# Softmax attention: projections, key maxima and attention of each layer in one program, with the maxima of two head pairs between the projection products

### What is the reference?

```python
q = (x @ Wq).reshape(B, T, 16, 8).transpose(0, 2, 1, 3)
k = (x @ Wk).reshape(B, T, 16, 8).transpose(0, 2, 1, 3)
v = (x @ Wv).reshape(B, T, 16, 64).transpose(0, 2, 1, 3)
scores = jnp.einsum('bhqd,bhkd->bhqk', q, k) / scale
scores = jnp.where(causal, jnp.asarray(-jnp.inf, scores.dtype), scores)
attn = jax.nn.softmax(scores, axis=-1)
out = jnp.einsum('bhqk,bhkd->bhqd', attn, v).transpose(0, 2, 1, 3).reshape(B, T, 1024)
x = x_in + out @ Wo                      # x is the layer norm of x_in
```

### Which lines change?

One program takes the place of two in each attention. The chunk loop is written out; normalised input, transposed input, parts and V have two buffers, and every projection product takes the next of four banks. ScalarE now applies the norm, and GpSimd computes both remainders of the bf16 split. V of the first batch is written straight to where the attention reads it. The maxima of head pairs 0 and 1 are computed between the projection products of chunks 4 to 7; pair 2 moves into the first group of rounds, which now has three pairs (54 units) instead of two (36). q and k of the first batch are loaded pair by pair from chunk 1 on. The two maxima are sent and fetched by the SyncE queue. The first group of rounds still waits for both.

```diff
-    LEAD = 3
+    FIRST, AHEAD = 2, 3
...
-                turn(0)
-                pe.wait_ge(loaded, NLOAD * 16)
-                loop(pe, NCH, chunk)
...
+        parts = m.sb("parts", [P, 2, 2, 3, CHUNK], BF16)
+        hT = stage
+        qk = probs[:, NPB - 1, :].rearrange("p (n x t) -> p n x t", n=2, x=2)
+        if WIDE:
+            vout = [probs[:, 0:2, :].rearrange("p n (h t) -> p (n h) t", t=TPC * DV).rearrange("p h (t e) -> p h t e", e=DV),
+                    work[:, :, :, :, :].rearrange("p a b v (h t) -> p (a b v h) t", t=TPC * DV).rearrange("p h (t e) -> p h t e", e=DV)]
...
+        psR, psT = banks[2:6], banks[6]
...
+        def owner(n):
+            if n < 2:
+                return "act"
+            return "dve" if not WIDE or n % 2 else "act"
...
+        def project_in(pe, k, n):
+            p = k * NPR + n
+            bank = psR[p % 4]
+            if n == 0:
+                pe.wait_ge(hT_ready, k + 1)
+            if p >= 4:
+                k0, n0 = divmod(p - 4, NPR)
+                pe.wait_ge(taken[owner(n0)], taken_by(owner(n0), k0, n0) + 1)
+            if n < 2:
+                last = nc.tensor.matmul(bank[:, :], (wq, wk)[n][:, :], hT[:, k % 2, :], start=True, stop=True)
+            elif WIDE:
+                j, vb = divmod(n - 2, VB)
+                last = nc.tensor.matmul(bank[:, 0:VW], hT[:, k % 2, j * P:(j + 1) * P], wv[:, vb * VW:(vb + 1) * VW], start=True, stop=True)
+            else:
+                for j in range(TPC):
+                    last = nc.tensor.matmul(bank[:, j * P:(j + 1) * P], hT[:, k % 2, j * P:(j + 1) * P], wv[:, :], start=True, stop=True)
+            last.then_inc(product, 1)
...
+        def first_rest(pool, k):
+            pool.wait_ge(part1, k + 1)
+            nc.gpsimd.tensor_tensor(qk[:, k % 2, :, :], qk[:, k % 2, :, :], parts[:, k % 2, :, 0, :], ALU.subtract).then_inc(rest1, 1)
...
+        def take_v(name, k, n):
...
+            if k < CPB:
+                dst = vs[:, heads, k * TPC + j, :]
+            else:
+                dst = vout[k % 2][:, heads, j, :]
+                if k >= CPB + 2:
+                    eng.wait_ge(v_sent[k % 2], 16 * (k // 2 - 1))
...
+        FRONT = {4: 10, 5: 10, 6: 10, 7: 6} if WIDE else {4: 6, 5: 9, 6: 9, 7: 12}
...
+        TURN, SECOND = (3, 6) if WIDE else (2, 2)
+        LOADS = {1: 0, 2: 1, 4: 2, 5: 3}
...
+            if t == 0:
+                units = [unit for pair in range(FIRST, AHEAD + 2) for unit in pair_units(pair)]
+                return units[sum(M_FIRST[:r]):sum(M_FIRST[:r + 1])]
...
+        M_FIRST = [5, 3, 5, 5, 6, 6, 6, 7, 4, 7]
...
+                for k in range(NCH - 1):
+                    send_qk(sp, k)
+                    if WIDE and k >= CPB:
+                        send_v(sp, k)
+                    if k == CPB - 1:
+                        for n in range(2):
+                            sp.wait_ge(qk_sent[n], 16 * QKS)
+                    if k in LOADS:
+                        load_qk(sp, 0, LOADS[k])
+                for pair in range(FIRST):
+                    send_maxima(sp, pair)
+                    fetch_maxima(sp, pair)
+                send_qk(sp, NCH - 1)
                 if WIDE:
-                    sp.wait_ge(v_sent, 16 * (NCH + 2))
...
+                for k in range(NCH):
+                    if k + 2 < NCH:
+                        shift(dve, k + 2)
+                    if k + 3 < NCH:
+                        statistics(dve, k + 3)
+                    for n in range(NPR):
+                        if owner(n) == "dve":
+                            take_v("dve", k, n)
+                        if front_turned(k, n) is not None:
+                            split_maxima(dve, front_turned(k, n))
+                        for unit in front_units(k, n):
+                            maximum(dve, *unit)
+                        if front_turned(k, n + 1) is not None:
+                            join_maxima(dve, front_turned(k, n + 1))
...
+                for k in range(NCH):
+                    for n in range(NPR):
+                        if n < 2:
+                            take_qk(act, k, n)
+                        elif owner(n) == "act":
+                            take_v("act", k, n)
+                        if n == 1:
+                            first_part(act, k)
+                            if k + 2 < NCH:
+                                normed(act, k + 2)
+                        if n == TURN and k + 1 < NCH:
+                            copy_hT(act, k + 1)
+                        if n == SECOND:
+                            second_part(act, k)
                 exps(act, 0)
...
-                pe.wait_ge(mask_made, 6)
-                for pair in range(LEAD):
-                    for unit in pair_units(pair):
-                        max_scores(pe, *unit)
-                    turn_maxima(pe, pair)
+                turn(pe, 0)
+                pe.wait_ge(loaded, NLOAD * 16)
+                for k in range(NCH):
+                    for n in range(NPR):
+                        project_in(pe, k, n)
+                        if n == TURN and k + 1 < NCH:
+                            turn(pe, k + 1)
+                        if front_turned(k, n) is not None:
+                            turn_maxima(pe, front_turned(k, n))
+                        units = front_units(k, n)
+                        if k == min(FRONT) and n == 0:
+                            pe.wait_ge(mask_made, 6)
+                        for unit in units:
+                            max_scores(pe, *unit)
+                if front_turned(NCH, 0) is not None:
+                    turn_maxima(pe, front_turned(NCH, 0))
+                for e in ("act", "dve"):
+                    pe.wait_ge(taken[e], taken_by(e, NCH, 0))
+                pe.wait_ge(ks_set, 16)
                 for n in range(UNITS[0]):
```

More of the change, by code:

```diff
@@ L1262, in group_attention @@
[L1262 to L1278, removed]
@@ L1540, in group_attention, with load_qk @@
         PACKS = 16 if WIDE else 16 * (GROUP + 1)
+        def load_qk(sp, b, pair):
+            for hd in (2 * pair, 2 * pair + 1):
+                toks, rows = slice(b * L, (b + 1) * L), slice(hd * DK, (hd + 1) * DK)
+                sp.dma_start(qs[0:9 * DK, hd, :], q_dram[rows, :, toks].rearrange("f r t -> (f r) t").unsqueeze(0).to_broadcast([3, 3 * DK, L])).then_inc(qk_in[pair], 16)
+                sp.dma_start(ks[0:9 * DK, hd, :], k_dram[hd, :, :, toks].rearrange("r f t -> (r f) t").unsqueeze(1).to_broadcast([3 * DK, 3, L])).then_inc(qk_in[pair], 16)
@@ new lines, in group_attention, with taken_by, statistics @@
+        tiles = lambda k: slice(k * TPC, (k + 1) * TPC)
+        def owner(n):
+            if n < 2:
+                return "act"
+            return "dve" if not WIDE or n % 2 else "act"
+        OWN = {e: [n for n in range(NPR) if owner(n) == e] for e in ("act", "dve")}
+        def taken_by(e, k, n):
+            return k * len(OWN[e]) + sum(o < n for o in OWN[e])
+        def statistics(dve, k):
+            for t in range(k * TPC, (k + 1) * TPC):
+                last = dve.bn_stats(stats[:, t, :], X[:, t, :])
+            last.then_inc(stats_ready, 1)
+            dve.wait_ge(stats_ready, k + 1)
+            dve.memset(hold[:, :], 0.0)
+            for t in range(k * TPC, (k + 1) * TPC):
+                last = dve.bn_aggr(mv[:, t, :], stats[:, t, :])
+            last.then_inc(mv_ready, 1)
+            dve.wait_ge(mv_ready, k + 1)
+            dve.tensor_scalar(var[:, tiles(k)], mv[:, tiles(k), 1], EPS, None, ALU.add).then_inc(var_ready, 1)
@@ new lines, in turn, with copy_hT @@
+        def turn(pe, k):
+            pe.wait_ge(h_ready, k + 1)
+            if k:
+                pe.wait_ge(hT_ready, k)
+            for j in range(TPC):
+                last = nc.tensor.transpose(psT[:, j * P:(j + 1) * P], h[:, k % 2, j, :], ident[:, :])
+            last.then_inc(turned, 1)
+        def copy_hT(act, k):
+            act.wait_ge(turned, k + 1)
+            if k >= 2:
+                act.wait_ge(product, (k - 1) * NPR)
+            nc.scalar.copy(hT[:, k % 2, :], psT[:, :]).then_inc(hT_ready, 1)
@@ new lines, in take_qk @@
+        def take_qk(act, k, n):
+            act.wait_ge(product, k * NPR + n + 1)
+            if n == 0 and k >= 2:
+                act.wait_ge(part3, k - 1)
+            dst, src = qk[:, k % 2, n, :], psR[(k * NPR + n) % 4][:, :]
+            if w.biases and n == 0:
+                last = nc.scalar.activation(dst, src, ACT.Identity, bias=qbias[:, 0:1], scale=qscale[:, 0:1])
+            elif w.biases:
+                last = nc.scalar.activation(dst, src, ACT.Identity, bias=bk[:, 0:1])
+            elif n == 0:
+                last = nc.scalar.activation(dst, src, ACT.Copy, scale=float(np.float32(DK ** -0.5)))
+            else:
+                last = nc.scalar.copy(dst, src)
+            last.then_inc(taken["act"], 1)
@@ new lines, in send_qk, with send_v @@
+        def send_qk(sp, k):
```

(75 more changed lines are left out.)

370 lines of the change are left out of this document (149 added, 221 removed).

### Where does the old version spend its time?

How to read it: one execution, slowest core, us unless ns; L and a number is a source line. 1 busy time by engine, 2 the same in 40 slices (tenths; PEclk the granted TensorE clock), 3 DMA queues, 4 the chain that set the end, 5 groups by cost and what they waited for, 6 DMA issues and landing times. The chain is left out here.

```text
span 2914.0 us, 38274 instructions
## 1 busy us (share of the span) xinstructions
PE 2514.1 (86%) x14090; PEld 1247.6 (43%) x14196; DVE 1402.5 (48%) x3039; ACT 1158.8 (40%) x2132; POOL 383.1 (13%) x386
## 2 busy tenths in 40 slices
PE   5885677999999999995546999964999999979998
PEld 3664432344444443434524455532344444435554
DVE  4864346555555555523165211144777777611110
ACT  2314241444444444444201333322466666643332
POOL 3646320000000000003422000022000000000000
PEclk9985896999999999996767999986799999989999
DMA  1004284112122121003120000014011111000001
GB/s 39 1 0 131 83 267 151 47 55 80 56 61 73 56 76 56 24 24 125 43 85 0 0 0 0 0 40 117 23 48 47 44 54 53 7 12 0 0 0 29
DMA packets 132148, 146.36 MB, mean 50 GB/s; under 512 B 32134, under 2 KB 87267, under 8 KB 131229
## 3 DMA queue, kind: packets, MB, share of 16 engines
q1 hardware_dynamic: 126876, 139.54, 15.7%
q0 software_dynamic: 5120, 4.78, 0.6%
HBM read 98.46 MB, written 45.19 MB: 49 GB/s over the span
## 5 line engine op out<-in xcount | busy, mean ns | idle before, releaser
L1606 DVE TENSOR_REDUCE smaa_table<-bank 128x4 f32<-128x512 f32 x576 | 377.7, 688 | 361.8 <-PE bank L1588 277.3
L1674 ACT ACTIVATE smaa_probs<-bank 128x512 f32<-128x512 f32 x576 | 323.9, 598 | 513.7 <-PE bank L1664 367.5
L1606 DVE TENSOR_REDUCE smba_table<-bank 128x4 f32<-128x512 f32 x576 | 369.8, 688 | 113.3 <-PE bank L1588 85.3
L1674 ACT ACTIVATE smba_probs<-bank 128x512 f32<-128x512 f32 x576 | 315.8, 600 | 205.9 <-PE bank L1664 143.4
L1690 PE MATMUL bank<-smaa_probs,smaa_vs 128*64 128x512 f32 (+3 forms) x1536 | 319.0, 508 | 4.3
L1588 PE MATMUL bank<-smbo_ks,smbo_qs 84*128 84x512 bf16 (+2 forms) x896 | 242.1, 321 | 31.7 <-PEq L1321 21.1
L1588 PE MATMUL bank<-smao_ks,smao_qs 72*128 72x512 bf16 (+2 forms) x896 | 240.5, 319 | 10.2 <-PEq L1321 5.0
L208 ACT ACTIVATE ffn_act<-bank,g_sh 128x512 f32<-128x512 f32 x128 | 87.9, 687 | 387.7 <-PE bank L263 387.7
L162 DVE SCALAR_TENSOR_TENSOR ffn_act<-bank,g_s,ffn_gate 128x512 f32<-128x512 f32 x64 | 48.0, 751 | 402.9 <-ACT ffn_gate L200 383.3
L1661 PE MATMUL bank<-smao_qs,smao_ks 74*128 74x512 bf16 (+3 forms) x768 | 232.5, 332 | 4.3 <-DMA smao_qs<-sma_m 2.1
L1661 PE MATMUL bank<-smbo_qs,smbo_ks 86*128 86x512 bf16 (+3 forms) x768 | 230.9, 331 | 4.6 <-ACT smba_probs L1674 2.7
(11 more groups left out here) (265 smaller groups left out, 3519.1 us busy)
## 6 DMA issues: line engine op xcount, KB each, us to landing
sma_v<-smap_vout SPq DMA_DIRECT2D x8, 2048.0 KB, 8.6
smaa_vs<-sma_v SPq DMA_DIRECT2D x16, 1024.0 KB, 10.3
smaa_spread<-sma_r SPq DMA_DIRECT2D x64, 256.0 KB
smao_qs<-sma_q SPq DMA_DIRECT2D x64, 144.0 KB
smao_ks<-sma_k SPq DMA_DIRECT2D x64, 144.0 KB
smbo_qs<-smb_q SPq DMA_DIRECT2D x64, 144.0 KB
smbo_ks<-smb_k SPq DMA_DIRECT2D x64, 144.0 KB
moe_wi<-in_L_ffn_wi_dram SPq DMA_DIRECT2D x16, 256.0 KB, 6.0
```

What stands on the lines that cost most here:

```text
L1606: nc.vector.tensor_reduce(out, src, AX.X, ALU.max).then_inc(m_taken, 1)
L1674: nc.scalar.activation(probs[:, g % NPB, n * 512:(n + 1) * 512], psS[(first_unit(g) + n) % NS][:, :], ACT.Exp).then_inc(p_ready, 1)
```

### What were the times without the change?

| | before |
|---|---|
| time, median of three | 2914.2 us |
| profiled execution, its own time | 2915.74 us |
| its span | 2914.0 us |
| TensorE (PE) busy | 2514.1 us, 86% |
| VectorE (DVE) busy | 1402.5 us, 48% |
| ScalarE (ACT) busy | 1158.8 us, 40% |
| GpSimd (POOL) busy | 383.1 us, 13% |
| TensorE clock granted, mean | 0.91 of full |

### What happened to the run time?

Run time went down by 3.5%.

The changed kernel takes 2811.32 us, median of four runs (2806.6 to 2814.22), against 2915.3 us (2909.48 to 2917.59) for the kernel before beside it, here the median of four runs where the 2914.2 us of the page before are that of three: a ratio of 0.9645 (95% interval 0.9623 to 0.9666), 104 us less. Its profiled execution has its own time of 2808.73 us and a span of 2807.0 us.

What follows compares the result with a forecast made beforehand. The prediction took the two attention fronts to wait on one chain and the rounds behind them to be filled by TensorE. Savings of 46 + 75 - 14 = 107 us gave 2810 us, range 2780 to 2855.

Steps and rivals of the forecast that it cites:

- the fronts of the two attentions: Start of sma and smb, where everything waits for one chain: the change acts there, saving 46 and 75 us.
- sma front: First attention, projections and maxima before the rounds: 106 us expected instead of 152, 46 saved.
- TensorE's work at full clock: In sma's front, 88 us by scaling busy time up to 480 us; less the third pair, the front's lower bound.
- The start: Beginning of sma's front: about 7 us added to TensorE's work.
- Losses to engines meeting in order and to the DMA queues: In sma's front: some 12 us added; the queues moved 230 GB/s there already.
- Sending and fetching the last maximum: End of sma's front: 5 us added to TensorE's work.
- smb front: Second attention, before its rounds: two buffers bring 12 + 24 + 35 + 5 = 76 us instead of 151, 75 saved.
- the chain of conversions: In smb's front, through three engines: sets the 9.37 us chunk; two buffers bring about 6, 8 or 9 with maxima.
- The third pair, moved into rounds that TensorE bounds: Maxima of the third pair, moved from the fronts into the rounds: costs about 7 us in each attention.
- The sum: Whole kernel: 46 + 75 - 14 = 107 us saved, predicted as 2810 us.
- Slower, if the DMA queues stalled every chunk and the clock fell: Rival starting in sma: fronts keep their length, moved pair paid on top, about 2930 us; chance of slower 0.03.

### Why was the prediction right, and where it was off?

The prediction was 2810 us, and 2811.32 us was measured. The main cause is as it said: the fronts of the two attentions (from the first statistics to the first Exp), where one chain kept all engines waiting, became shorter, and the rounds behind them, which TensorE fills, did not. By the traces the fronts went from 154.0 + 148.3 to 101.3 + 73.9 us, 127.1 less. The largest single part is the overlap of the maxima with the projection products: with the maxima put back behind the products, and nothing else changed, the kernel took 2848.7 us, 37.4 more. The second buffer for q, k and their bf16 parts is worth 25.2 us (2836.6 with one buffer), V of the first batch written in place 12.3 us (2823.6 through memory). All three undone gave 2889.7 us, 78.4 more than the changed kernel, which is 104 us faster than the one before.

**sma front, 106 us forecast instead of 152; 101.3 measured, for 154.0.** Right in mechanism, 6.7 us more gained than the 46 forecast, with two terms off in opposite directions. The bound was TensorE's work at full clock, 88 us less the third pair, and the trace has it there: 45.05 of 49 us busy in chunks 4 to 7 at a clock of 1.00. By the busy times and clocks of the rows the work was about 84 us, for some 82 in the sum; the 88 were read up to 480 us, before the third pair was done, so taking a whole pair off them was a little too much. The start, set at 7 us, took 8.7. Losses to engines meeting in order and to the DMA queues were set at 12 us and hardly came: from the first copy of q out of a bank to the last split of a maximum into bf16 parts TensorE was busy for 81.4 of 82.7 us, at a clock of 0.98. Sending and fetching the last maximum was set at 5 us and took 10: the last split was at 426.14 us, the first Exp at 436.1. One line of VectorE's timeline, then those of the SyncE queue (issue time, time until issued), then one of TensorE's:

```profile
426.14 0.28 DVE L1615 SCALAR_TENSOR_TENSOR sma_mparts<-bank,sma_mparts 16x128 bf16<-16x128 f32 x1
...
418.59 0.56 SPq L1494 DMA_DIRECT2D sma_v<-sma_probs  x1
419.20 6.09 SPq L1622 DMA_DIRECT2D sma_m<-sma_mparts  x1
430.42 0.26 SPq L1630 DMA_DIRECT2D sma_qs<-sma_m  x1
430.73 0.33 SPq L1622 DMA_DIRECT2D sma_m<-sma_mparts  x1
432.14 0.24 SPq L1630 DMA_DIRECT2D sma_qs<-sma_m  x1
...
433.72 0.59 PE L1651 MATMUL bank<-sma_qs,sma_ks 74*128 74x512 bf16 x1 [5.36 <-DMA sma_qs<-sma_m]
```

The maximum of pair 0 was split by 404.6 us, but its place in the queue's list is behind the sends of chunk 6. Its issue began at 419.20, right behind 2 MB of V, and took 11.2 us to land; the V ahead of it took 11.6 from 418.59, so the two landed within 0.2 us. That of pair 1, with nothing large ahead, took 1.4 us from 430.73, but had to wait for pair 0's round trip, for both are in one queue. Another 1.28 us ahead of the first Exp, beginning at 434.77, are a load of ScalarE's function table, which the kernel before did not have there. In smb, without V, the last split was 4.0 us before the first Exp.

**smb front, 76 us forecast instead of 151; 73.9 measured, for 148.3.** Right, term by term: 8.7 us of start for the 12 forecast, 26.5 for 24 in the four chunks without maxima, 34.9 for 35 from there to the end of the last split, 3.8 for 5 from there to the first Exp. The 151 us for the old front end with the fetch of the third pair's maximum at 2069.98 us, for which the first Exp, at 2067.8, did not wait. That the chain of conversions set the old 9.37 us was borne out by the kernel with one buffer for q, k and their parts: 10.2 us a chunk without maxima and 10.2 to 10.6 with them.

**The third pair, moved into rounds that TensorE bounds, 7 us in each attention. This is the term that was mis-sized.** It measured 13.7 us in sma (11.4 to 12.0 in the five other kernels that have the pair there) and 11.4 in smb, 25.1 for 14. The forecast counted only TensorE's work at full clock. The first groups got 8.1 and 7.7 us more TensorE busy time; times the granted clock (0.90 for 0.94 in sma, 0.96 for 0.94 in smb) that is 5.2 and 8.1 us at full clock, so the 7 us were fair for the work itself, and in sma a lower clock came on top. They also got 3.9 and 3.8 us more idle time, and 3.0 and 3.2 us of waits for VectorE to take a maximum out of one of two banks, which the old groups did not have: 54 reductions of 0.69 us are 37 us in a group that had lasted 34 us in smb up to its second outputs. That it is this pair, and not transfers or the clock at the start of the rounds, was shown by moving it back between the projection products: the rounds became 12.9 and 9.9 us shorter, the fronts 4.0 and 7.2 us longer, and the kernel took 2801.7 us. The Trainium skill, VectorE: DVE Perf Modes, section "Rules for kernel authors", says of `tensor_reduce` on a hot path that "it's the slowest DVE op". Here the reduction of 128x512 took 688 ns, and the copy of V of the same shape out of a bank 0.69 us, so against that copy it was not the slower one; the measurement decides.

**The sum.** 46 + 75 - 14 = 107 us was forecast (2914 less 107 is 2807, given as 2810); by the traces it is 52.7 + 74.4 - 25.1 = 102.0, and 5.0 us lie in code that the change does not touch. The stretch ahead of sma alone, the same code in eight kernels, took 332.4 to 338.0 us in their traces, so these 5 us are not counted for the change. The gain of the sma front, 6.7 us underestimated, and the cost of the moved pairs, 11.1 us underestimated, cancelled in part, and within the sma front losses that did not come paid for a slower last maximum. That the total came within 2 us is in part luck: it is better than its terms.

**Slower, if the DMA queues stalled every chunk and the clock fell.** It did not happen: the clock was 1.00 in chunks 4 to 7 of sma at a DMA share of 0.85. How near the queues were to a limit there is not shown: the kernel that sends V of the first batch out and reads it back, 8.4 MB more, adds these transfers ahead of and behind that stretch. It had its last split as early as the changed kernel (91.4 us from the first statistics, for 91.3), and its front grew by 12.9 us because the read of V was issued ahead of the maxima: the first Exp came 22.8 us after that split instead of 10.0.

**What stays open.** With those three parts undone and the loads of q and k put back to where they stood before, ahead of the sends of chunks 6 and 7, the kernel took 2894.9 us, 5.2 more than without these late loads. To the kernel before (2915.8 us beside it) 20.8 us are missing. The third pair accounts for some 6: it took 15 us of each old front, and the old rounds are 12.0 and 12.2 us shorter. Nor did undoing the parts give the old fronts back one by one. In smb the front was 112.7 us for 148.3, 35.6 less, of which the pair explains 15. In sma it was 147.5 for 154.0, only 6.5 less, which is 8.5 longer than a pair less would leave it, and its chunks came 12.1 us apart on average where the old ones came 10.4. So the prices above are those of each part within the new program, not shares of the 104 us. What the new program has beyond them in smb is seen in two places of the traces: the start, from the first statistics to the first copy of q out of a bank, took 8.7 us for 14.2, and the maxima began 14.8 us earlier against the conversions of chunk 7 than with a second program behind a barrier. Against it stands the first remainder of the bf16 split on GpSimd, 2.12 us where VectorE took 1.22. No kernel was run that puts the barrier alone back, so its worth is argued, not shown.

### What carries over to other kernels?

Look for stretches in which two engines only pass banks to and fro and the granted clock is at its lower level: laid between independent matmuls, such work may cost little more than a third (30 units of maxima in sma 9.3 us instead of 25), as long as the engine that empties the banks has idle time there. When such work is moved instead into a stretch that TensorE already fills, price it by the busy time it adds and then ask whether the engine that empties the banks still keeps up there; here that second question was another 4 us in each attention. Look at what stands in one queue ahead of the small transfer that the next stage waits for: the read of 4.2 MB of V there made sma's front 12.9 us longer while its chunks kept their pace. And a stall in one chain costs little where the next stage does not wait for that chain: the late loads cost 0.2 us in smb's front, where the conversions waited 5.0 us at most and the maxima began ahead of them, and 6.5 us in sma's, where they waited 11.6 us and the maxima began behind them.

### What did the runs show of the hardware that was not expected?

A small transfer pays for the large one ahead of it in its queue. From the start of its issue to its landing the maximum of the first pair took 11.2 us behind 2 MB of V, 11.4 us behind the read of 4.2 MB of V (in the kernel that sends V through memory), 3.9 us in smb behind the parts of q and k; the maximum of the second pair, with nothing large ahead, 1.4 us in both attentions. The Trainium skill, DMA: Bandwidth & Descriptors, section "Queues, rings and completion order", says that the semaphore increment of a DMA lands only after every earlier write of the same DMA engine; the durations agree with it, though no run here separates that rule from the plain filling of the queue.

The same upstream code put the start of sma at 332.4 to 338.0 us over the eight programs, so a difference of 3 us in a stretch that was not changed means nothing here.
